# A quantised feed-forward layer: its gate's 16 bit rounding finished on VectorE, and the product with its maximum in one instruction

## The chip, the cores and the metric

The kernel is one program on one core of a Trainium2 chip. It runs a whole network of four layers from tokens to output in one launch. The metric is the device time of that launch in microseconds (us), median of several runs. The change touches one stage of it, the quantised feed-forward block of the second layer, which runs about 40% into the span.

## The reference, cut to what matters

```python
def act_qdq(x):                       # 16 bit, one scale for the whole tensor
    scale = jnp.maximum(jnp.max(jnp.abs(x)) / qmax, 1e-12)
    return jnp.clip(jnp.round(x / scale), -qmax - 1.0, qmax) * scale
def fixed_qdq_u16(x):                 # 16 bit, fixed scale 1/65536
    return jnp.clip(jnp.round(x * 65536.0), 0.0, 65535.0) / 65536.0
x = act_qdq(x)
up = act_qdq(x @ lpbq_dequant(w_up).T)
gate = act_qdq(x @ lpbq_dequant(w_gate).T)
sig = fixed_qdq_u16(jax.nn.sigmoid(gate))
gate = act_qdq(gate * sig)
o = act_qdq(gate * up)
return o @ lpbq_dequant(w_down).T
```

There are 1536 tokens (16 images of 96), 256 features and 768 hidden features. Each act_qdq needs the largest magnitude of a whole tensor before its first element can be rounded, so the five of them (X, UP, GATE, GATED, OUT) cut the stage into parts that cannot overlap freely.

## The kernel before

The stage is the function `quantised`. Hidden features lie on the 128 partitions, so `up` and `gate` are six tiles (HK1 = 6) of 128 x 1536 fp32 numbers each. Every engine has its own in-order program, written out by hand; semaphores (the `S.` signals) are the only link between engines, and a wait holds up all that stands behind it on its engine.

The parts, in order of time:

1. TensorE turns the weights (L2552 to L2558), VectorE quantises X. TensorE then makes 48 products of 128 x 384 (`PAIRS`: first all of up, then all of gate; six tiles of four chunks), ScalarE moves each from PSUM to SBUF (L2620), and VectorE takes its largest magnitude into `tops` (L2687). Behind some of gate's chunks the rounding of `up` is put in (ScalarE L2615, VectorE L2673). Eight PSUM banks let TensorE run up to eight products ahead of VectorE.
2. `scale_of` (L2654): VectorE reduces `tops` to one column (L2656), GpSimd takes the maximum over the partitions (partition_all_reduce, L2584), VectorE makes the scale and its reciprocal (L2663, L2665). ScalarE waits for that.
3. The gate loop, which the change rewrites. ScalarE rounds a tile by adding a large constant, 1.5 * 2^23 (`rounds`, L2615). VectorE takes the constant off and multiplies the scale back (`back`, L2673), which releases ScalarE (`sig_free`) to take the sigmoid into one of two buffers in xT (L2637) and to multiply by 65536 and add the constant (L2639). GpSimd takes the constant off and clips (L2593). VectorE multiplies gate by that (L2709), frees the buffer (`sig_used`), and reduces the tile to its largest magnitude (L2713). VectorE's program is two tiles behind: in turn m it does `back` of tile m and then the product and the maximum of tile m - 2. ScalarE's is one behind: `rounds` of tile m, then sigmoid and rounding of tile m - 1. Sigmoid k must wait until the product of tile k - 2 has freed its buffer.
4. `scale_of(GATED)`, then ScalarE rounds the six tiles, VectorE multiplies each by `up` (L2720) and reduces it (L2722); `scale_of(OUT)`, then rounding and `back` again, and TensorE makes the last products (L2575) as tiles come free.

TensorE has nothing to do in parts 2 to 4 until the last `back`. A `drain` on VectorE makes the next instruction wait for the one before it to be written.

Of the kernel before, what the change touches and what calls it, by code (L numbers as in the profile page):

```python
# [23 lines left out]
ALU = mybir.AluOpType  # L24
ACT = mybir.ActivationFunctionType
AX = mybir.AxisListType

P = 128
# [14 lines left out]
CHUNKS = 4  # L43
# [11 lines left out]
ROUND = 12582912.0  # L55
# [5 lines left out]
HK1 = HIDDEN1 // P  # L61
# [2459 lines left out]
def quantised(nc, core, ctx):  # L2521
# [3 lines left out]
    S = core  # L2525

    def sb(name, shape):
        return ctx.enter_context(nc.sbuf_tensor(name, shape, F32))
# [3 lines left out]
    up = sb("up", [P, HK1, TOKENS])  # L2532
    gate = sb("gate_act", [P, HK1, TOKENS])
    tops = sb("tops", [P, 2, HK1 * CHUNKS])
    scales = sb("scales", [P, 5, 4])
    wT = S.yT[:, :, :].rearrange("p m t -> p (m t)").rearrange("p (w k n) -> p w k n", w=2, k=DK)
    ps = core.ps
    ident = col(core, "ident")
    X, UP, GATE, GATED, OUT = range(5)
    for s in (S.product_ready, S.copied, S.top_ready, S.all_ready, S.scale_ready, S.moved, S.sig_ready, S.sig_free,  # L2540
              S.x_ready, S.slot_free[0], S.rounded_ready, S.part_rounded, S.sig_used):
        s.turns(0)
    PAIRS = [(w, m, c) for w in range(2) for m in range(HK1) for c in range(CHUNKS)]
    HALF_PAIRS = HK1 * CHUNKS
    BUFS = 2
# [5 lines left out]
    with nc.Block() as block:  # L2551
        @block.tensor  # L2552
        def _(pe):
# [8 lines left out]
            pe.wait_ge(S.x_ready.sem, S.x_ready.value(0, 1))  # L2562
            for n, (w, m, c) in enumerate(PAIRS):
                if n >= 8:
# [4 lines left out]
                last.then_inc(S.product_ready.sem, 1)  # L2569
            pe.wait_ge(S.top_ready.sem, S.top_ready.value(0, len(PAIRS)))  # L2570
            for k in range(HK1):
# [8 lines left out]
        @block.gpsimd  # L2580
        def _(pool):
            def scale(n):
                pool.wait_ge(S.all_ready.sem, S.all_ready.value(0, n + 1))
                nc.gpsimd.partition_all_reduce(scales[:, n, 1:2], scales[:, n, 0:1], P, bass.bass_isa.ReduceOp.max  # L2584
                                               ).then_inc(S.scale_ready.sem, 1)

            for n in (X, UP, GATE):
                scale(n)
            for m in range(HK1):

                sig = S.xT[:, m % BUFS, :]
                pool.wait_ge(S.part_rounded.sem, S.part_rounded.value(0, m + 1))
                nc.gpsimd.tensor_scalar(sig, sig, ROUND, 65535.0, ALU.subtract, ALU.min).then_inc(S.sig_ready.sem, 1)  # L2593
            for n in (GATED, OUT):
                scale(n)

        @block.scalar
        def _(act):
            for n in range(9):
                act.wait_ge(S.product_ready.sem, S.product_ready.value(0, n + 1))  # L2600
                for q in range(4):

                    w, rest = divmod(4 * n + q, 2 * HK1)
                    if w < 2:
                        a, k = divmod(rest, DK)
                        out = wT[:, w, k, a * P:(a + 1) * P]
                    else:
                        a, k = divmod(rest, HK1)
                        out = downT[:, k, a * P:(a + 1) * P]
                    last = nc.scalar.activation(out, ps[:, n % 4, q * P:(q + 1) * P], ACT.Copy)  # L2610
                last.then_inc(S.copied.sem, 1)

            def rounds(x, n):

                nc.scalar.activation(x, x, ACT.Identity, bias=rounding, scale=scales[:, n, 3:4]  # L2615
                                     ).then_inc(S.rounded_ready.sem, 1)

            for n, (w, m, c) in enumerate(PAIRS):
                act.wait_ge(S.product_ready.sem, S.product_ready.value(0, 9 + n + 1))
                nc.scalar.activation((up, gate)[w][:, m, c * CT:(c + 1) * CT], ps[:, n % 8, 0:CT],  # L2620
                                     ACT.Copy).then_inc(S.slot_free[0].sem, 1)
                done = n - HALF_PAIRS - 3
                if done >= 0 and done % 3 == 0 and done // 3 < HK1:
                    if done == 0:
                        act.wait_ge(S.x_ready.sem, S.x_ready.value(0, 2))
                    rounds(up[:, done // 3, :], UP)
            act.wait_ge(S.x_ready.sem, S.x_ready.value(0, 3))
            for m in range(HK1 + 1):
                if m < HK1:
                    rounds(gate[:, m, :], GATE)  # L2630
                if m >= 1:
                    k = m - 1
                    sig = S.xT[:, k % BUFS, :]
                    if k >= BUFS:
                        act.wait_ge(S.sig_used.sem, S.sig_used.value(0, k - BUFS + 1))
                    act.wait_ge(S.sig_free.sem, S.sig_free.value(0, k + 1))
                    nc.scalar.activation(sig, gate[:, k, :], ACT.Sigmoid)  # L2637
                    act.drain()
                    nc.scalar.activation(sig, sig, ACT.Identity, bias=rounding, scale=65536.0).then_inc(S.part_rounded.sem, 1)  # L2639
            act.wait_ge(S.x_ready.sem, S.x_ready.value(0, 4))  # L2640
            for m in range(HK1):
                rounds(gate[:, m, :], GATED)
            act.wait_ge(S.x_ready.sem, S.x_ready.value(0, 5))
            for m in range(HK1):
                rounds(gate[:, m, :], OUT)
            for c in range(CHUNKS):
                for m in range(DK):
                    n = 2 * c + m
                    act.wait_ge(S.product_ready.sem, S.product_ready.value(0, 9 + len(PAIRS) + n + 1))
                    nc.scalar.activation(S.yT[:, m, c * CT:(c + 1) * CT], ps[:, n, 0:CT], ACT.Copy)  # L2650

        @block.vector
        def _(dve):
# [17 lines left out]
            def back(x, n):  # L2671

                return nc.vector.tensor_scalar(x, x, ROUND, scales[:, n, 2:3], ALU.subtract, ALU.mult)  # L2673

            def wait_rounded(count):
                dve.wait_ge(S.rounded_ready.sem, S.rounded_ready.value(0, count))
# [6 lines left out]
            taken = 0  # L2683
            for n, (w, m, c) in enumerate(PAIRS):

                dve.wait_ge(S.slot_free[0].sem, S.slot_free[0].value(0, n + 1))
                nc.vector.tensor_reduce(tops[:, w, m * CHUNKS + c:m * CHUNKS + c + 1], (up, gate)[w][:, m, c * CT:(c + 1) * CT],  # L2687
                                        AX.X, ALU.max, apply_absolute_value=True).then_inc(S.top_ready.sem, 1)
                if n == HALF_PAIRS - 1:
                    dve.drain()  # L2690
                    scale_of(UP, tops[:, 0, :])
                    dve.sem_inc(S.x_ready.sem, 1)
                after = n - HALF_PAIRS - 6
                if after >= 0 and after % 3 == 0 and taken < HK1:
                    wait_rounded(UP0 + taken + 1)
                    back(up[:, taken, :], UP)
                    taken += 1
            dve.drain()
            scale_of(GATE, tops[:, 1, :])
            dve.sem_inc(S.x_ready.sem, 1)  # L2700
            for m in range(HK1 + 2):
                if m < HK1:
                    wait_rounded(GATE0 + m + 1)
                    back(gate[:, m, :], GATE).then_inc(S.sig_free.sem, 1)
                if m >= 2:

                    k = m - 2
                    dve.wait_ge(S.sig_ready.sem, S.sig_ready.value(0, k + 1))
                    nc.vector.scalar_tensor_tensor(gate[:, k, :], S.xT[:, k % BUFS, :], 1.0 / 65536.0, gate[:, k, :],  # L2709
                                                   ALU.mult, ALU.mult)  # L2710
                    dve.drain()
                    dve.sem_inc(S.sig_used.sem, 1)
                    nc.vector.tensor_reduce(tops[:, 0, k:k + 1], gate[:, k, :], AX.X, ALU.max, apply_absolute_value=True)  # L2713
            dve.drain()
            scale_of(GATED, tops[:, 0, 0:HK1])
            dve.sem_inc(S.x_ready.sem, 1)
            for m in range(HK1):

# [4 lines left out]
            dve.drain()  # L2723
            scale_of(OUT, tops[:, 1, 0:HK1], scales[:, GATED, 2:3])
            dve.sem_inc(S.x_ready.sem, 1)
            for m in range(HK1):
                wait_rounded(OUT0 + m + 1)
                back(gate[:, m, :], OUT).then_inc(S.moved.sem, 1)
    N = len(PAIRS)
    S.sig_used.close(HK1)  # L2730
    S.product_ready.close(9 + N + 2 * CHUNKS)
# [2 lines left out]
    S.all_ready.close(5)  # L2734
    S.scale_ready.close(5)
    S.moved.close(HK1)
    S.sig_ready.close(HK1)
    S.sig_free.close(HK1)
    S.part_rounded.close(HK1)
    S.rounded_ready.close(4 * HK1)  # L2740
# [249 lines left out]
```

## Time and profile before

| | before |
|---|---|
| median of 3 runs | 1662.85 us (1661.78 to 1664.48) |
| profiled execution, its own time | 1664.03 us |
| its span, first to last instruction | 1662.1 us |
| TensorE busy | 1165.8 us (70%) |
| VectorE busy | 866.3 us (52%) |
| ScalarE busy | 526.1 us (32%) |
| GpSimd busy | 283.4 us (17%) |

PE is TensorE's matmul, PEld its weight loads, DVE VectorE, ACT ScalarE, POOL GpSimd, SP SyncE; a name with q behind it (DVEq) is that engine's sequencer. Times in the rows are us from the start of the span. In a timeline a row is one instruction: its start, its duration, engine, line, operation, output and inputs, and in brackets how long its engine had been idle before it and what ended that.

### The profile page before, as it was taken

What the parts mean: (1) busy time and instruction counts of PE and PEld (TensorE: products, weight loads), DVE (VectorE), ACT (ScalarE), POOL (GpSimd) and SP (SyncE); (2) the same over time, 40 slices, a digit from 0 to 9 for tenths busy, and PEclk for the clock granted to TensorE, in tenths of its full rate; (3) what the DMA queues carried; (4) which work ended last, traced back from release to release, by engine and by line L of the source; (5) the groups of instructions that cost most, each with busy time, mean ns of one, the idle gap of its engine ahead of it and who ended that gap; (6) DMA issues with size and microseconds to landing.
All of it is one profiled execution on the core that took longest, in us unless ns stands there. A gap on an engine that the chain in (4) does not pass through costs nothing. (4 is left out here: it accounts for less than half of the span.)

```text
span 1662.1 us, 21227 instructions
## 1 busy us (share of the span) xinstructions
PE 1165.8 (70%) x7455; PEld 736.7 (44%) x7455; DVE 866.3 (52%) x1740; ACT 526.1 (32%) x934; POOL 283.4 (17%) x279
## 2 busy tenths in 40 slices
PE   6778874798377769305699888779866656209996
PEld 2444442565234445103355544545433333109996
DVE  1555556364544464675544444440355666516774
ACT  1343432132256444742222422232132221202331
POOL 0300100365100000350011111100011110271222
PEclk9588776799597779757677999879968787559998
DMA  4200006322200000000000000010000000225553
GB/s 166 77 1 0 0 1 247 143 80 60 76 1 1 1 1 0 0 0 0 15 1 1 0 0 0 3 60 10 1 1 1 0 0 1 71 76 154 170 147 82
DMA packets 25612, 68.49 MB, mean 41 GB/s; under 512 B 3776, under 2 KB 17064, under 8 KB 22784
## 3 DMA queue, kind: packets, MB, share of 16 engines
q1 hardware_dynamic: 15184, 46.86, 8.2%
q0 software_dynamic: 8864, 16.18, 4.2%
q10 hardware_dynamic: 1488, 4.45, 0.8%
q8 instruction: 46, 0.75, 0.2%
q14 instruction: 30, 0.25, 0.1%
HBM read 52.18 MB, written 18.32 MB: 42 GB/s over the span
## 5 line engine op out<-in xcount | busy, mean ns | idle before, releaser
L2575 PE MATMUL ps<-gate_act,downT 128*128 128x384 f32 x96 | 33.4, 513 | 89.2 <-DVE gate_act L2673 89.2
L1212 POOL TENSOR_TENSOR wide<-qT,con 128x192 f32<-128x192 f32 x64 | 42.3, 687 | 249.5 <-PE ps L693 121.0
L804 PE MATMUL ps<-oT,late_w 128*128 128x384 f32 x96 | 51.2, 707 | 38.0 <-DVEq L918 34.3
L2398 ACT ACTIVATE gelu_out<-ps 128x768 f32<-128x768 f32 x32 | 26.0, 813 | 162.8 <-PE ps L265 152.6
L378 PE MATMUL ps<-con,xn 96*128 96x96 f32 x192 | 32.7, 371 | 58.7 <-DVE xn L439 58.7
L678 PE MATMUL ps<-late_w,xc 128*96 128x512 f32 (+1 forms) x192 | 71.2, 524 | 2.9 <-DVE rot L870 2.6
L693 PE MATMUL ps<-wide,kT 64*96 64x384 f32 x256 | 63.4, 580 | 14.0 <-DVEq L918 11.6
L404 DVE TENSOR_TENSOR h<-ps,h 96x256 f32<-96x256 f32 x96 | 37.0, 391 | 67.4 <-PE ps L370 67.4
L727 PEld LDWEIGHTS ps<-vals,weights 96*96 96x96 f32 x512 | 55.1, 191 | 29.7 <-ACTq L1106 10.8
L2567 PE MATMUL ps<-xT,yT 128*128 128x384 f32 x192 | 63.9, 497 | 4.5 <-DVE xT L2673 4.5
L370 PE MATMUL ps<-con,yT 128*96 128x128 f32 (+1 forms) x224 | 49.1, 330 | 23.2 <-DVE h L404 10.0
L2575 PEld LDWEIGHTS ps<-gate_act,downT 128*128 128x128 f32 x96 | 19.3, 202 | 103.3 <-issue 91.8
L727 PE MATMUL ps<-vals,weights 96*96 96x64 f32 x512 | 59.3, 279 | 8.2 <-DVEq L953 8.2
L963 DVE RECIPROCAL recip<-ps 128x96 f32<-128x96 f32 x64 | 48.4, 756 | 31.8 <-PE ps L720 21.5
L702 PE MATMUL ps<-con,probs 96*96 96x96 f32 x256 | 36.6, 304 | 34.4 <-ACTq L1120 26.8
L2013 PE MATMUL ps<-expert_raw,x_turned 128*128 x124 | 60.4, 611 | 0.0
L2487 POOL DMA_INDIRECT total<-rows_made,row_owner x24 | 38.3, 1597 | 123.1 <-DVE rows_made L2449 118.2
L666 PE MATMUL ps<-xc,late_w 128*128 128x384 f32 x128 | 51.6, 556 | 10.5 <-DVEq L860 8.2
L378 PEld LDWEIGHTS ps<-con,xn 96*128 96x128 f32 x192 | 27.9, 204 | 64.2 <-DVE xn L439 61.2
L263 PE MATMUL ps<-w_parts,hidden_parts 128*128 128x256 f32 x192 | 55.2, 287 | 0.0
L948 DVE SCALAR_TENSOR_TENSOR weights<-ps,decay 96x768 f32<-96x768 f32 x32 | 30.5, 952 | 46.8 <-PE ps L693 45.0
L702 PEld LDWEIGHTS ps<-con,probs 96*96 96x96 f32 x256 | 29.3, 159 | 57.6 <-ACT probs L1097 39.8
(370 smaller groups left out, 2920.5 us busy)
## 6 DMA issues: line engine op xcount, KB each, us to landing
w_raw<-in_moe SPq DMA_DIRECT2D x16, 1024.0 KB, 5.0
expert_raw<-in_moe SPq DMA_DIRECT2D x8, 768.0 KB, 8.0
xb<-zeros POOLq DMA_DIRECT2D x8, 387.0 KB, 6.1
rows_in<-xb SPq DMA_DIRECT2D x8, 387.0 KB, 5.7
late_w<-in_att SPq DMA_DIRECT2D x1, 3072.0 KB, 26.4
rows_back<-made SPq DMA_DIRECT2D x8, 384.0 KB, 6.8
raw_w<-in_raw SPq DMA_DIRECT2D x1, 2304.0 KB, 17.0
expert_w<-in_moe SPq DMA_DIRECT2D x1, 2048.0 KB, 8.2
```

The lines of the kernel that those rows point to most:

```text
L263: nc.tensor.matmul(out, lhs[0], rhs[0], start=start, stop=False)
L370: last = nc.tensor.transpose(back[i % RING][0:rows, m * P:(m + 1) * P], yT[:, m, i * SEQ:i * SEQ + rows], ident)
L378: last = nc.tensor.transpose(forth[i % RING][:, m, :], xn[:, i % XN, m * P:(m + 1) * P], ident[0:SEQ, 0:SEQ])
L666: last = nc.tensor.matmul(bank(name, m)[0:width, 0:CT], lhs, rhs, start=k == 0, stop=k == k_parts - 1)
L678: last = nc.tensor.matmul(bank(name, b)[0:R, 0:width], lhs, rhs, start=k == 0, stop=k == k_parts - 1)
L693: last = nc.tensor.matmul(scores[slot(name)][0:R, b, :, :], stat_raw[half, m, g * R:(g + 1) * R], wide[half, g % 2, m, :, :], start=True, ...
L702: last = nc.tensor.transpose(turned[0:R, n // 4, n % 4, :], probs[:, u % PB, n, :], ident[0:R, 0:R])
L727: last = nc.tensor.matmul(sums[:, head, :], weights[:, u % WB, n, :], vals[:, g, at:at + WINDOW], start=True, stop=True)
L804: last = nc.tensor.matmul(bank(name, m)[:, 0:CT], wo[:, k, m * P:(m + 1) * P], oT[:, k, :], start=k == 0, stop=k == OK - 1)
L2013: last = nc.tensor.matmul(up_ps[t % 2], xp[:, t % 2, k, :], w, start=k == 0, stop=k == DK - 1)
L2567: last = nc.tensor.matmul(ps[:, n % 8, 0:CT], wT[:, w, k, m * P:(m + 1) * P], S.xT[:, k, c * CT:(c + 1) * CT], start=k == 0, stop=k == DK - 1)
L2575: last = nc.tensor.matmul(ps[:, 2 * c + m, 0:CT], downT[:, k, m * P:(m + 1) * P], gate[:, k, c * CT:(c + 1) * CT], start=k == 0, stop=k == ...
```

## The change

GpSimd's subtraction and clip (L2593) goes to VectorE, in front of the product. The product and the maximum of the gated tile become one instruction, `tensor_tensor_reduce`, which writes out = in0 * in1 * scale and the maximum of out beside it. It takes a maximum and not a largest magnitude. So `back` of the gate multiplies with the scale of turned sign, the sigmoid gets a factor of -1 for its input, and the maximum of the products is that of the negative gated values. The largest positive gated value is worked out from the largest gate, since x * sigmoid(x) grows with x where x is positive: VectorE also takes the plain maximum of each gate tile (`highest`), reduces the six to one column `top`, rounds it as the gate is rounded, ScalarE takes its sigmoid, VectorE rounds and multiplies it into a seventh column of `tops`. The last `back` multiplies with a turned scale to give the sign back.

```diff
+    highest = sb("highest", [P, HK1 + 3])
+    turned_scale = sb("turned_scale", [P, 2])
+    top, top_sig = highest[:, HK1:HK1 + 1], highest[:, HK1 + 1:HK1 + 2]
 # GpSimd
-            for m in range(HK1):
-                sig = S.xT[:, m % BUFS, :]
-                pool.wait_ge(S.part_rounded.sem, S.part_rounded.value(0, m + 1))
-                nc.gpsimd.tensor_scalar(sig, sig, ROUND, 65535.0, ALU.subtract, ALU.min).then_inc(S.sig_ready.sem, 1)
 # ScalarE
-                    nc.scalar.activation(sig, gate[:, k, :], ACT.Sigmoid)
+                    if k == 1:
+                        nc.scalar.activation(top_sig, top, ACT.Sigmoid)
+                    nc.scalar.activation(sig, gate[:, k, :], ACT.Sigmoid, scale=-1.0)
 # VectorE, loop over the products
+                if w == 1 and c == CHUNKS - 1:
+                    nc.vector.tensor_reduce(highest[:, m:m + 1], gate[:, m, :], AX.X, ALU.max)
 # VectorE, behind scale_of(GATE) and the signal to ScalarE
+            nc.vector.tensor_scalar(turned_scale[:, 0:1], scales[:, GATE, 2:3], -1.0, None, ALU.mult)
+            nc.vector.tensor_reduce(top, highest[:, 0:HK1], AX.X, ALU.max)
+            dve.drain()
+            nc.vector.tensor_scalar(top, top, scales[:, GATE, 3:4], ROUND, ALU.mult, ALU.add)
+            dve.drain()
+            back(top, GATE)
+            dve.drain()
 # VectorE, gate loop
-                    back(gate[:, m, :], GATE).then_inc(S.sig_free.sem, 1)
+                    nc.vector.tensor_scalar(gate[:, m, :], gate[:, m, :], ROUND, turned_scale[:, 0:1], ALU.subtract, ALU.mult
+                                            ).then_inc(S.sig_free.sem, 1)
-                    dve.wait_ge(S.sig_ready.sem, S.sig_ready.value(0, k + 1))
-                    nc.vector.scalar_tensor_tensor(gate[:, k, :], S.xT[:, k % BUFS, :], 1.0 / 65536.0, gate[:, k, :],
-                                                   ALU.mult, ALU.mult)
+                    sig = S.xT[:, k % BUFS, :]
+                    dve.wait_ge(S.part_rounded.sem, S.part_rounded.value(0, k + 1))
+                    nc.vector.tensor_scalar(sig, sig, ROUND, 65535.0, ALU.subtract, ALU.min)
+                    if k == 1:
+                        nc.vector.tensor_scalar(top_sig, top_sig, 65536.0, ROUND, ALU.mult, ALU.add)
+                        dve.drain()
+                        nc.vector.tensor_scalar(top_sig, top_sig, ROUND, 65535.0, ALU.subtract, ALU.min)
+                        dve.drain()
+                        nc.vector.scalar_tensor_tensor(tops[:, 0, HK1:HK1 + 1], top_sig, 1.0 / 65536.0, top, ALU.mult, ALU.mult)
+                    dve.drain()
+                    nc.vector.tensor_tensor_reduce(out=gate[:, k, :], in0=sig, in1=gate[:, k, :], op0=ALU.mult, op1=ALU.max,
+                                                   scale=1.0 / 65536.0, scalar=0.0, accum_out=tops[:, 0, k:k + 1])
                     dve.drain()
                     dve.sem_inc(S.sig_used.sem, 1)
-                    nc.vector.tensor_reduce(tops[:, 0, k:k + 1], gate[:, k, :], AX.X, ALU.max, apply_absolute_value=True)
-            scale_of(GATED, tops[:, 0, 0:HK1])
+            scale_of(GATED, tops[:, 0, 0:HK1 + 1])
 # VectorE, behind scale_of(OUT) and the signal to ScalarE
+            nc.vector.tensor_scalar(turned_scale[:, 1:2], scales[:, OUT, 2:3], -1.0, None, ALU.mult)
+            dve.drain()
-                back(gate[:, m, :], OUT).then_inc(S.moved.sem, 1)
+                nc.vector.tensor_scalar(gate[:, m, :], gate[:, m, :], ROUND, turned_scale[:, 1:2], ALU.subtract, ALU.mult
+                                        ).then_inc(S.moved.sem, 1)
```

## Rows read from the trace of the kernel before

**Rows 1.** Windows: length, busy PE, PEld, DVE, ACT, POOL (instructions), clock, DMA share.

```profile
649.00:679.00 30.00, 29.07 (x91) 16.82 (x89) 18.88 (x32) 19.94 (x29) 0.00 (x0) 1.00 0.00 1
...
679.00:740.00 61.00, 0.00 (x0) 0.00 (x0) 42.39 (x25) 29.19 (x20) 37.86 (x8) 0.53 0.00 0
...
767.00:801.00 34.00, 33.37 (x96) 19.29 (x96) 5.27 (x6) 10.61 (x13) 0.00 (x0) 0.93 0.00 0
```

**Rows 2.** Timeline, all engines, end of gate's products and the gate's scale.

```profile
674.11 1.20 DVE L2687 TENSOR_REDUCE tops<-gate_act 128x1 f32<-128x384 f32 x2 [0.45 <-ACT gate_act L2620]
...
676.52 1.01 DVE L2673 TENSOR_SCALAR up<-up,scales 128x1536 f32<-128x1536 f32 x1
...
678.63 0.55 DVE L2687 TENSOR_REDUCE tops<-gate_act 128x1 f32<-128x384 f32 x1 [0.64 <-ACT gate_act L2620]
679.27 0.18 DVE L2656 TENSOR_REDUCE scales<-tops 128x1 f32<-128x24 f32 x1
679.57 0.35 POOL L2584 PARTITION_ALL_REDUCE scales<-scales  x1 [30.60 <-DVEq L2657]
...
680.40 3.23 ACT L2615 ACTIVATE gate_act<-gate_act,con,scales 128x1536 f32<-128x1536 f32 x2 [1.81 <-DVEq L2666]
```

**Rows 3.** Timeline, VectorE and ScalarE, the first gate tiles.

```profile
682.11 1.02 DVE L2673 TENSOR_SCALAR gate_act<-gate_act,scales 128x1536 f32<-128x1536 f32 x1 [1.76 <-ACT gate_act L2615]
683.65 1.28 ACT L2637 ACT_TABLE_LOAD   x1
...
684.94 1.48 ACT L2637 ACTIVATE xT<-gate_act 128x1536 f32<-128x1536 f32 x1
...
687.98 1.65 ACT L2615 ACTIVATE gate_act<-gate_act,con,scales 128x1536 f32<-128x1536 f32 x1
...
689.54 1.47 ACT L2637 ACTIVATE xT<-gate_act 128x1536 f32<-128x1536 f32 x1
...
691.08 1.58 ACT L2639 ACTIVATE xT<-xT,con 128x1536 f32<-128x1536 f32 x1
692.56 1.65 ACT L2615 ACTIVATE gate_act<-gate_act,con,scales 128x1536 f32<-128x1536 f32 x1
```

**Rows 4.** Timeline, VectorE and ScalarE, the same loop later.

```profile
694.34 5.60 DVE L2709 SCALAR_TENSOR_TENSOR gate_act<-xT,gate_act 128x1536 f32<-128x1536 f32 x1
700.01 1.48 ACT L2637 ACTIVATE xT<-gate_act 128x1536 f32<-128x1536 f32 x1 [5.80 <-DVEq L2711]
...
701.73 1.01 DVE L2673 TENSOR_SCALAR gate_act<-gate_act,scales 128x1536 f32<-128x1536 f32 x1
702.66 1.75 DVE L2709 SCALAR_TENSOR_TENSOR gate_act<-xT,gate_act 128x1536 f32<-128x1536 f32 x1
...
704.53 1.75 DVE L2713 TENSOR_REDUCE tops<-gate_act 128x1 f32<-128x1536 f32 x1
```

**Rows 5.** GpSimd's two lines: instructions, duration ns min/median/max, first and last start.

```profile
L2593 POOL TENSOR_SCALAR xT<-xT x6: 5430/6190/6942, 688.2 to 725.8; 128x1536 f32<-128x1536 f32 x6
L2593 POOLq MODIFY_POOL_CONFIG  x2: 83/83/83, 679.9 to 679.9; - x2
...
L2584 POOLq MODIFY_POOL_CONFIG  x4: 11/11/11, 603.4 to 733.0; - x4
```

**Rows 6.** Timeline, all engines, the scale of the gated values.

```profile
736.44 0.16 DVE L2656 TENSOR_REDUCE scales<-tops 128x1 f32<-128x6 f32 x1
738.80 0.38 POOL L2584 PARTITION_ALL_REDUCE scales<-scales  x1 [6.11 <-issue]
739.21 0.15 DVE L2663 TENSOR_SCALAR scales<-scales 128x1 f32<-128x1 f32 x1 [2.62 <-POOL scales L2584]
...
739.67 9.46 ACT L2615 ACTIVATE gate_act<-gate_act,con,scales 128x1536 f32<-128x1536 f32 x6 [16.04 <-DVEq L2666]
```

**Rows 7.** Window at the start of the last products, columns as in rows 1.

```profile
767.00:769.00 2.00, 1.69 (x3) 1.11 (x4) 1.19 (x2) 2.00 (x2) 0.00 (x0) 0.50 0.00 0
```

**Rows 8.** Timeline, a 128x1 activation on ScalarE, in the stage behind.

```profile
802.76 0.20 ACT L270 ACTIVATE spare<-con 128x1 f32<-128x1 f32 x1
```

More of the change, by code:

```diff
@@ L2736, in quantised @@
     S.moved.close(HK1)
-    S.sig_ready.close(HK1)
     S.sig_free.close(HK1)
```

## The prediction

> **What bounds the kernel now.** I read the windows of the stage first. While gate's products are made TensorE is busy 29.07 of 30.00 us and sets the pace; in the 61 us behind it does nothing, and the last products fill their 34 us again [rows 1]. So the gate loop is a hole in TensorE's work, and every us of the chain through VectorE, ScalarE and GpSimd there is a us of the span. The stretch to shorten runs from the reduction that opens the gate's scale, 679.27 [rows 2], to the one that opens the scale of the gated values, 736.44 [rows 6]: 57.17 us.
>
> The timeline of the loop next. ScalarE, where nothing holds it, needs per tile 1.56 us for the rounding (687.98 to 689.54), 1.54 for the sigmoid (to 691.08) and 1.48 for the second rounding (to 692.56): 4.58 us [rows 3]. It is held instead: the sigmoid at 700.01 had been idle 5.80 us for a buffer [rows 4]. Behind that stands GpSimd: its six clips take 6.19 us each in the median, up to 6.94 [rows 5], and they hurt twice. A VectorE product that takes 1.75 us at 702.66 took 5.60 at 694.34 [rows 4], while GpSimd worked through its clips, the first of which began at 688.2 [rows 5]. Six tiles at 4.58 would be 27.5 us; the loop takes twice that.
>
> The line view of GpSimd last. Between clips and partition maxima it changes its configuration: twice for the clips (679.9), four times for the maxima, the last at 733.0 [rows 5]. The maximum behind that started only at 738.80, after 6.11 us of "issue", and 2.36 us after VectorE's reduction had begun [rows 6]; the gate's maximum, which followed another maximum, started 0.30 us after its reduction [rows 2].
>
> **The change part by part.**
>
> *The plain maximum of each gate tile*, six reductions of 128 x 1536 at 1.75 us (1.67 where the next follows at once, as the one at 704.53 would be after the row ahead of it; I use 1.67) [rows 4]. VectorE is busy 18.88 of 30.00 us in that window [rows 1], so 11.1 are free and five of them need 8.4. Their lag is gone before the end: behind the fifth come two chunk maxima (1.20 for a pair at 674.11), one `back` (1.01 at 676.52) and a further chunk maximum, which then wait on nothing, and the last chunk starts at 678.63 as before, having been idle 0.64 [rows 2]. TensorE runs eight banks ahead and does not feel it. The sixth stands behind the last chunk with no cover: +1.67 us. If VectorE fell behind for good it could be all six, +10.0; if some cover remained, 0. I take 1.67.
>
> *The small instructions behind the gate's scale.* Five of 128 x 1, about 0.23 us each with a drain (two of that size fill 739.21 to 739.67 [rows 6]): 1.1 us, beside ScalarE's first rounding of 1.65, whose signal is given ahead of them: 0. The turned scale behind OUT hides in the same way, and all multiplications by a turned scale cost what they did. Without the cover each chain would cost its own 1.1 and 0.23.
>
> *The gate loop.* VectorE per tile now: `back` 0.93 (701.73 to 702.66), the clip as the same form of instruction 1.02 [rows 3] with a drain 1.14, and the new product. The trace has no instruction that writes a product and its maximum. Product alone and maximum alone take 1.75 each [rows 4], and the fastest row of this size is 1.02, the slowest 5.60; I take 1.76, since both halves stream the same elements once, and 1.88 with drain and signal (702.66 to 704.53 is 1.87). Sum 3.95, below ScalarE's 4.58: ScalarE sets the pace. Its chain, all 1.67 late: first rounding at 682.07 (680.40 in rows 2), the third 7.58 later (680.40 to 687.98 [rows 2, 3], table load included), then a tile per 4.58. The fourth starts at 694.43, 0.20 more for the sigmoid of `top` [rows 8].
>
> Two places hold ScalarE. In tile 1 VectorE has three more small instructions, 0.69: `back` 3 starts 1.71 after the fourth rounding (as 680.40 to 682.11), 696.14, then 0.93 + 1.14 + 0.69 + 1.88 = 700.78 with the signal, and sigmoid 3 would have started at 694.43 + 4.58 + 1.56 = 700.57. It starts 0.27 late, with 0.06 for a signal. And at the end: call the start of the sixth rounding R = 694.43 + 2 x 4.58 + 0.27 = 703.86. VectorE turns tile 5 back from R + 1.71, then handles tile 3 until R + 5.66; ScalarE, which has no further tile to round, was ready for the last sigmoid at R + 4.58 and starts it at R + 5.72. Its rounding ends at R + 8.84. VectorE has done tile 4 by R + 8.68, so the last clip and product run from R + 8.90 to R + 11.92 = 715.78. Before: 736.44. Gain 20.66, the sixth reduction paid.
>
> *The scale of the gated values.* GpSimd has only maxima left in this stage, so the change of configuration at 733.0 should go, and the start fall from 2.36 to 0.30 us behind the reduction: gain 2.06, or 0 if it stays.
>
> *Nothing is late next.* The parts behind run on signals of these same engines. TensorE's clock had fallen to half, 1.2 GHz, by the end of the pause of 89 us (0.50 at 767 [rows 7]; mean 0.53 over its first 61 [rows 1]), so a pause of 66 ends at the same level and the last products keep their 33.4.
>
> Sum: 20.66 + 2.06 = 22.7 us, from 1664.03 of the profiled execution 1641.3. The median of the runs is 1.2 lower, which gives 1640.2. About 0.2% (3.3 us) is what can be told from no change.
>
> A rule that speaks against the change: the Trainium skill, "Vector Engine (DVE) Microarchitecture Reference", section "Points that are easy to get wrong", says that the instruction form with a scalar and two tensors runs at half throughput when both sources lie in SBUF and are not bf16, as no read port is left for the accumulator. Here that form with two fp32 sources takes 1.75 us for 1536 elements, no more than the one-source reduction [rows 4], so the trace disagrees as long as nothing is accumulated; with a maximum beside it no row here tells. The skill's "VectorE: DVE Perf Modes", section "Two Vector instructions with no wait between them", counts an instruction that also writes its accumulator as two; priced as the 0.15 us of the small row [rows 6], which is an estimate, three of the six would be on the path and the sum would be 1640.7.
>
> **The rivals.**
>
> *The product with its maximum runs at half speed.* The second half of the time of such a product is some 1.60 us of streaming (1.75 less the 0.15 of a 128 x 1 instruction [rows 4, 6]). VectorE then needs 3.36 for it, 3.95 + 1.60 = 5.55 a tile, and sets the pace: from `back` 2 at 680.40 + 1.67 + 7.58 + 1.71 = 691.36, four tiles of 5.55, 0.69, and two without `back` of 4.62, to 723.49. 7.7 lost, time 1647.9. For it: one instruction does two instructions' work. Against it: neither half alone is slower than one element per step.
>
> *The new instruction is as slow as the slowest row*, 5.60: a tile 7.79, 691.36 + 31.2 + 0.7 + 2 x 6.86 = 736.9, and with the 2.06 a gain of 1.6: no difference that can be measured, 1661.3. Against it: 5.60 was taken only beside GpSimd, which is gone.
>
> *Slower: VectorE pays a change of program at each use*, as GpSimd does between its two lines. Place: in front of each of the six new instructions, which alternate with others. Price: GpSimd's 6.11 us of issue [rows 6], so 1.76 + 6.11 = 7.87, a tile 10.06, and 691.36 + 40.2 + 0.7 + 2 x 9.13 = 750.6: 14.1 later than before, 12.1 with the 2.06, time 1674.9. It decides from about 6.4 us per instruction on ((1.6 + 3.3) / 6 more than 5.60). Against it: VectorE changes between kinds of instruction all through these rows within 0.1 us.
>
> *GpSimd's configuration stays, or VectorE falls behind over gate's products.* 2.06 less, or up to 8.3 less: 1642.3 to 1648.5. Against it: only maxima remain, and 11.1 us are free.
>
> **How the numbers follow.** Forecast 1640.2, chance 0.77. Half speed 1647.9, 0.11. Configuration or lag 0.06. No measurable difference 0.03. Slower by program changes 0.03. Faster is thus 0.94, same 0.03, slower 0.03. The forecast's own ends are the product at 1.02 (VectorE then waits only for ScalarE; 1.1 for the last buffer hold and 0.7 at the end gained: 1638.4) and three small accumulator reads and another 2 us of lag: 1643. With the half-speed case taken in, and 1 us below for the runs' spread, the range is 1637.0 to 1648.5, which leaves out under 0.1.
>
> **What would show it.** GpSimd without a clip, and the gated maximum starting some 0.3 us behind its reduction. ScalarE without a wait above 1.2 us between the first rounding and the last sigmoid, tiles 4.58 apart. The new instruction at 1.7 to 1.95 us. About 34.9 us from the gate's scale to that of the gated values instead of 57.17, the former 1.67 later. VectorE never late for TensorE's banks. The prediction is wrong if the new instruction takes over 2.5 us (VectorE then sets the pace), or if the stage behind gives back what is gained here.

## The result, and the profile after

The changed kernel takes 1635.63 us (median of 4, 1635.05 to 1637.18) against 1663.57 for the kernel before beside it; the ratio is 0.9835, interval 0.9818 to 0.9852. That is 27.9 us faster, where 22.7 were forecast (1640.2, range 1637.0 to 1648.5): the right way, but faster than the range allowed.

The gate's scale and the gate loop after the change, from the timeline of all engines (columns as in [rows 2 to 4]):

```profile
676.79 1.09 DVE L2687 TENSOR_REDUCE tops<-gate_act 128x1 f32<-128x384 f32 x2
...
677.80 1.74 DVE L2694 TENSOR_REDUCE highest<-gate_act 128x1 f32<-128x1536 f32 x1
679.61 0.18 DVE L2656 TENSOR_REDUCE scales<-tops 128x1 f32<-128x24 f32 x1
679.91 0.35 POOL L2587 PARTITION_ALL_REDUCE scales<-scales  x1 [32.24 <-DVEq L2657]
...
680.75 3.23 ACT L2613 ACTIVATE gate_act<-gate_act,con,scales 128x1536 f32<-128x1536 f32 x2 [3.46 <-DVEq L2666]
...
694.56 1.47 ACT L2637 ACTIVATE xT<-gate_act 128x1536 f32<-128x1536 f32 x1
...
699.13 1.47 ACT L2637 ACTIVATE xT<-gate_act 128x1536 f32<-128x1536 f32 x1
...
705.84 1.76 DVE L2728 CUSTOM_DVE_ANT_0 gate_act<-xT,gate_act 128x1536 f32<-128x1536 f32 x1
707.52 0.08 DVE L2728 DVE_READ_ACCUMULATOR2_ANT tops<- 128x1 f32 x1
707.67 1.48 ACT L2637 ACTIVATE xT<-gate_act 128x1536 f32<-128x1536 f32 x1 [0.85 <-DVEq L2730]
...
713.83 0.16 DVE L2656 TENSOR_REDUCE scales<-tops 128x1 f32<-128x7 f32 x1 [0.17 <-issue]
714.12 0.35 POOL L2587 PARTITION_ALL_REDUCE scales<-scales  x1 [33.85 <-DVEq L2657]
```

The sigmoids follow each other at ScalarE's own pace (694.56 to 699.13: 4.57), with one hold of 0.85 before the last, where one of 5.80 stood in [rows 4]. From the gate's scale to that of the gated values it is 34.22 us (679.61 to 713.83) instead of 57.17, and GpSimd's maximum starts 0.29 behind its reduction instead of 2.36 [rows 6]. The lines of GpSimd's maxima and of the new instruction (columns as in [rows 5]):

```profile
L2587 POOL PARTITION_ALL_REDUCE scales<-scales x5: 350/350/375, 608.2 to 738.0; - x5
L2587 POOLq MODIFY_POOL_CONFIG  x2: 11/11/11, 602.4 to 602.5; - x2
```

```profile
L2728 DVE CUSTOM_DVE_ANT_0 gate_act<-xT,gate_act x6: 1757/1758/1760, 692.0 to 711.9; 128x1536 f32<-128x1536 f32 x6
L2728 DVE DVE_READ_ACCUMULATOR2_ANT tops<- x6: 81/83/84, 693.7 to 713.6; 128x1 f32 x6
```

Only the two configurations ahead of X's maximum are left of the six. The product with its maximum takes 1.758 us, as long as either half alone [rows 4], and 0.083 for the read of the maximum.

Where the difference of the two spans lies is read from TensorE's timeline. Each fence has the first product of up and the first of the last products, the first fence for the kernel before, the second for the changed one.

```profile
614.21 2.44 PE L2567 MATMUL ps<-xT,yT 128*128 128x384 f32 x4 [4.48 <-DVE xT L2673]
...
767.32 33.37 PE L2575 MATMUL ps<-gate_act,downT 128*128 128x384 f32 x96 [89.25 <-DVE gate_act L2673]
```

```profile
612.92 2.79 PE L2570 MATMUL ps<-xT,yT 128*128 128x384 f32 x5 [4.20 <-DVE xT L2673]
...
742.22 33.47 PE L2578 MATMUL ps<-gate_act,downT 128*128 128x384 f32 x96 [65.46 <-DVE gate_act L2748]
```

| us | before | after | difference |
|---|---|---|---|
| start to the first product of up | 614.2 | 612.9 | 1.3 |
| first product of up to first of the last products | 153.1 | 129.3 | 23.8 |
| from there to the end of the span | 894.8 | 891.8 | 3.0 |

23.8 us were saved in the stage. 1.3 lie ahead of it, where both programs compute the same, and 3.0 behind it. In the part behind, the largest piece is 16 products in the third layer's attention, 1.5 of the 3.0. Here are TensorE's timeline of the kernel before and its windows (columns as in [rows 1]):

```profile
1027.78 0.49 PE L737 MATMUL ps<-con,scaled 96*128 96x96 f32 x4
1030.79 0.58 PE L737 MATMUL ps<-con,scaled 96*128 96x96 f32 x4 [2.51 <-ACT oT L1125]
1032.02 8.35 PE L804 MATMUL ps<-oT,late_w 128*128 128x384 f32 x16 [0.66 <-ACT oT L1125]
```

```profile
1026.00:1031.11 5.11, 2.60 (x13) 1.29 (x11) 1.28 (x2) 2.43 (x5) 0.00 (x0) 1.00 0.00 0
1031.11:1032.02 0.91, 0.26 (x3) 0.01 (x2) 0.00 (x0) 0.49 (x1) 0.00 (x0) 0.50 0.00 0
1034.00:1037.00 3.00, 3.00 (x6) 1.67 (x5) 0.00 (x0) 0.00 (x0) 0.00 (x0) 0.50 0.00 0
1037.00:1040.00 3.00, 3.00 (x9) 1.48 (x7) 0.00 (x0) 0.58 (x1) 0.00 (x0) 0.84 0.00 0
```

The same of the changed kernel:

```profile
1002.57 0.49 PE L737 MATMUL ps<-con,scaled 96*128 96x96 f32 x4
1005.58 0.52 PE L737 MATMUL ps<-con,scaled 96*128 96x96 f32 x4 [2.52 <-ACT oT L1125]
1006.76 6.83 PE L804 MATMUL ps<-oT,late_w 128*128 128x384 f32 x16 [0.66 <-ACT oT L1125]
```

```profile
1001.00:1006.21 5.21, 2.59 (x13) 1.16 (x11) 1.28 (x2) 2.30 (x6) 0.00 (x0) 1.00 0.00 0
1006.21:1006.76 0.55, 0.00 (x0) 0.01 (x1) 0.00 (x0) 0.42 (x1) 0.00 (x0) 0.50 0.00 0
1009.00:1013.00 4.00, 4.00 (x13) 2.34 (x12) 0.00 (x0) 0.58 (x1) 0.00 (x0) 0.92 0.00 0
```

Both programs pause for the same 2.5 us and in both the granted clock falls to its lower level, 1.2 GHz. In the kernel before it is still there from 1034 to 1037 and the 16 products take 8.35 us; in the changed one its mean from 1009 on is 0.92 and they take 6.83. Work and waits are the same; the clock is not. It does not fall at the same place either: in the kernel before at 1031.11, while the four products at 1030.79 still run and 0.91 us ahead of the 16, in the changed one at 1006.21, when those four are over and 0.55 ahead.

### The profile page after: what moved, and what is told of

Its sections match the earlier page's. It is cut to its first block and busy times, and to the rows that moved or that the text cites. A ratio compares the mean times of both kernels' runs of the same rounds, so it can differ in the third digit from the quotient of the medians.

```text
span 1634.1 us, 21250 instructions
## 1 busy us (share of the span) xinstructions
PE 1156.9 (71%) x7455; PEld 731.2 (45%) x7455; DVE 857.1 (52%) x1760; ACT 526.3 (32%) x935; POOL 246.5 (15%) x273
## 5 line engine op out<-in xcount | busy, mean ns | idle before, releaser
L378 PEld LDWEIGHTS ps<-con,xn 96*128 96x128 f32 x192 | 27.9, 204 | 64.3 <-DVE xn L439 61.2
L720 PE MATMUL ps<-weights,vals 96*32 96x96 f32 x1024 | 39.8, 281 | 21.0 <-DVE oT L965 19.9
```

The source lines that it names most:

```text
L378: last = nc.tensor.transpose(forth[i % RING][:, m, :], xn[:, i % XN, m * P:(m + 1) * P], ident[0:SEQ, 0:SEQ])
```

## The experiments

**The same kernels again.** No edit.

> The changed kernel once more, unaltered, timed in five rounds against the kernel before. Known so far: in the two traces the stage itself became 23.7 us shorter (from the products of up and gate to the last products), 1.3 us of difference had come up ahead of the stage and 3.0 us came up behind it, 28.0 in all; the medians differ by 27.9. Theory A (TensorE's clock falls to its lower level at other moments when the stages behind begin at other times; the part behind the stage is a real and repeatable gain): the difference of the medians stays at 27 to 29 us. Theory B (the 4 us outside the stage are the scatter of single executions): with more runs the difference goes to 23.7 plus or minus 1.5. Theory C (the change of the program itself, its layout or its other instructions, makes stages elsewhere faster): 27 to 29 us, and the same 4 us outside the stage in each profile.

Measured: 1636.36 us (5 executions, 1635.19 to 1638.45) against 1663.14, ratio 0.9839 (0.9826 to 0.9853). Its trace has 129.3 in the stage and 891.6 behind it, as the first, and 612.7 ahead. The difference is 26.8, just under the 27 to 29 of theories A and C and over the 22.2 to 25.2 of B.

> The kernel before, unaltered, as a measure of what single executions and single profiles scatter by. All theories: the ratio is 1.000 within its interval. Theory B expects its profile to differ from the first profile of the same kernel by 2 to 4 us summed over the stages outside the feed-forward block, with places where TensorE's clock falls in the one and not in the other; theories A and C expect less than 1 us of such differences.

Measured: ratio 1.0001 (0.9992 to 1.0011). Its trace has 612.9 ahead of the stage, as the changed kernel's, and 895.2 behind, as the first profile's 894.8. So the 1.3 us ahead are scatter between executions of one program, and the 3.0 behind are not: they come back each time. Theory B is right for the first and wrong for the second. Without the 1.3, the stage and the part behind make 26.8, the difference of the second comparison. The scatter ahead is larger than these two pairs show: in the twelve traces with nothing added ahead of the stage, that part takes 611.4 to 615.0.

**Delays.** Idle reductions ahead of the scale of the gated values, 13 first:

```diff
+            for _ in range(13):
+                dve.drain()
+                nc.vector.tensor_reduce(highest[:, HK1 + 2:HK1 + 3], up[:, 0, :], AX.X, ALU.max)
             dve.drain()
             scale_of(GATED, tops[:, 0, 0:HK1 + 1])
```

> The changed kernel with 13 idle reductions of 128 x 1536 on VectorE (1.75 us and a drain, about 1.83 each, 23.8 us) put in between the last gated tile and the scale of the gated values, so that all that follows begins as late as it did before the change, behind a pause of TensorE of about 89 us. It computes the same. If the gain were all in the stage and nothing but scatter outside it (theory B): 1635.6 + 23.8 = 1659.4 less the 4 us that would be scatter, thus anything from 1659 to 1663. Theory A (the 3 us behind the stage come from where the clock falls, which goes by when the stages begin): the stages behind take their old time again, 1662 to 1664. Theory C (the program's layout or instructions elsewhere): the 4 us stay gained, 1659 to 1660, with the stages behind as fast as in the changed kernel.

Measured: 1663.04 us, ratio 0.9999 (0.999 to 1.0008). A delay of 23.8 us (the stage 153.1 again) cost 26.7 against 1636.36. The last products start at 767.33 and the stages behind take 894.8, as in the kernel before; the 16 products take 8.44. With the changed program in place, the gain behind the stage is gone as soon as these stages begin at the old time. That refutes theory C, by which the gain would have stayed.

The delay had brought back the long pause of TensorE too. The next run is to set the two apart (A1 the start, A2 the pause): the same 13 reductions, on xT, ahead of `scale_of(X, x)`.

> The changed kernel with the same 13 idle reductions (23.7 us) at another place: on VectorE at the start of the feed-forward block, ahead of the scale of X, where TensorE has nothing else to do either. The last products then start as late as they did before the change (about 767 us), but behind the short pause of TensorE (66 us), not the long one (89). With the delay inside the long pause the time was 1663.0, 26.7 above the changed kernel and 3 us more than the delay. Theory A1 (what the stages behind take goes by the time at which they begin): again 3 us more than the delay, 1663 plus or minus 1, with the loss in the attention behind. Theory A2 (it goes by the length of TensorE's pause): the stages behind are as fast as in the changed kernel, 1660.

Measured: 1658.95 us (0.9968, 0.9959 to 0.9978), the number of neither theory, since the delay itself was worth only 21.6 (32.01 us instead of 10.45 from VectorE's last wait ahead of X's scale to the first product of up): it covered most of the 2.75 us for which VectorE had waited for GpSimd at X's scale. So the trace is read instead. TensorE's first of the last products in this run, with its 16 products, and then in the run with the fusion alone (below), which happens to begin at the same time behind a long pause:

```profile
764.64 1.62 PE L2578 MATMUL ps<-gate_act,downT 128*128 128x384 f32 x2 [65.46 <-DVE gate_act L2751]
...
1028.53 8.38 PE L804 MATMUL ps<-oT,late_w 128*128 128x384 f32 x16 [0.66 <-ACT oT L1125]
```

```profile
764.80 1.61 PE L2578 MATMUL ps<-gate_act,downT 128*128 128x384 f32 x2 [86.84 <-DVE gate_act L2751]
...
1028.46 8.46 PE L804 MATMUL ps<-oT,late_w 128*128 128x384 f32 x16 [0.66 <-ACT oT L1125]
```

Pauses of 65 and 87 us, starts 0.2 us apart, and the same slow products; from there to the end 893.7 and 893.6. The changed kernel has the same short pause and fast products. So the length of the pause does not decide it, and A2 is refuted; a shift with the short pause kept is enough for the slow case. Two shorter delays, 6 reductions and 2:

> The changed kernel with 6 instead of 13 idle reductions between the last gated tile and its scale: 10.9 us later. Theory A1 or A2 with a gradual loss: 1636.4 + 10.9 + 1.4 = 1648.7. Either theory with a loss in steps, at places where TensorE's clock falls or does not: anything between 1645 and 1651, and in the trace a stretch of the attention at the lower clock that the changed kernel does not have, or the other way round. No effect outside the stage: 1647.3.

Measured: 1651.72 us (0.9924, 0.9907 to 0.9941), in the trace the start at 755.3, then 897.3: more than behind any later start. The loss is not gradual in the delay. Nor is it the same in each execution: two of the four, the traced one among them, took 1654.5 and 1654.6 (mean granted clock 0.801 and 0.804), the other two 1648.5 and 1648.9 (0.808 and 0.809), so the median stands between two groups and 897.3 belongs to the slower one.

> The changed kernel with two idle reductions (3.6 us) between the last gated tile and its scale, so that the last products start at 745.8 to 747. From there to the end it took 891 to 892 us where they started at 740.3 to 742.2, and 897 where they started at 749.8 and 755.3. If that goes by the time at which the stages begin, it is one of the two here or lies between, with the two stretches of the third layer's attention (18.0 and 17.7 in the fast case, 19.6 and 18.7 in the slow one) as the first to show it: 1640.0 if all is fast, 1642 to 1645 if slow. If it goes with the program instead, this program being the changed kernel's but for two instructions, 1640.

Measured: 1641.27 us (0.9861, 0.9846 to 0.9876), between the two numbers expected; in the trace, which is of the slowest of the four executions (1642.88), the start at 746.5, then 894.6. The stretches named were as fast as in the changed kernel (the 16 products take 6.83), and another was slow: in the fourth layer's attention the clock is at its lower level for most of 7 us where the changed kernel keeps the higher one. The windows of this run come first, then those of the same stretch of the changed kernel:

```profile
1321.00:1325.00 4.00, 3.90 (x36) 2.68 (x37) 3.03 (x6) 0.00 (x0) 0.00 (x0) 0.50 0.00 0
1325.00:1328.00 3.00, 3.00 (x13) 1.19 (x15) 0.00 (x0) 0.07 (x1) 0.00 (x0) 0.56 0.00 0
```

```profile
1317.10:1321.10 4.00, 3.88 (x56) 2.40 (x60) 3.05 (x6) 0.20 (x1) 0.00 (x0) 1.00 0.00 0
1321.10:1324.10 3.00, 3.00 (x36) 1.93 (x28) 1.75 (x3) 0.85 (x2) 0.00 (x0) 1.00 0.00 0
```

All traces by start of the last products, with the time from there to the end of the span:

| start, us | to the end, us | kernel |
|---|---|---|
| 740.3, 740.7 | 891.0, 891.7 | the further version, twice |
| 740.7, 742.0, 742.2 | 891.7, 891.6, 891.8 | changed, three times |
| 746.5 | 894.6 | 2 reductions |
| 749.8 | 897.0 | clip alone |
| 755.3 | 897.3 | 6 reductions |
| 764.6, 764.8 | 893.7, 893.6 | early delay; fusion alone |
| 765.9, 767.3, 767.3 | 895.2, 894.8, 894.8 | before, twice; 13 reductions |

Starts within 0.5 us of each other give times within 0.8 us of each other, also where one stands behind the short pause and the other behind the long one (764.6 and 764.8); the best and the worst are 6 us apart. But the start, counted from the span's beginning, is not the cause itself. The changed kernel's three starts are 1.5 us apart and the times behind them agree to 0.3 us; 764.8 and 765.9 are only 1.1 apart and their times differ by 1.6.

For the 16 products the traces show what goes with the fast and the slow case: where the clock's fall lies against the work. In six traces it falls 0.51 to 0.56 us ahead of the first of the 16, when the four products before them are over, and the 16 take 6.82 to 6.84 us: the changed kernel three times, the further version twice, and the 2 reductions. In the other seven it falls 0.68 to 1.02 us ahead, when those four are not yet over, and the 16 take 8.29 to 8.46. No trace lies between. That is a match in 13 traces and not an experiment on the place itself. Why a shift puts the fall at one place or the other is not settled, and the other stretches are not sorted in this way here.

**The parts of the change.** The clip on VectorE, with the old product and the old maximum:

```diff
-                nc.gpsimd.tensor_scalar(sig, sig, ROUND, 65535.0, ALU.subtract, ALU.min).then_inc(S.sig_ready.sem, 1)
+                    dve.wait_ge(S.part_rounded.sem, S.part_rounded.value(0, k + 1))
+                    nc.vector.tensor_scalar(sig, sig, ROUND, 65535.0, ALU.subtract, ALU.min)
+                    dve.drain()
```

> One part of the change alone: the clip moves from GpSimd to VectorE, in front of the old product and the old reduction to the largest magnitude; no instruction that does both, no turned sign, no plain maximum of the gate tiles. VectorE then needs per tile 0.93 for back, 1.07 for the clip with a drain, 1.87 for the product and 1.75 for the maximum, 5.6 us, and sets the pace instead of ScalarE (4.58). My theory: from the third back at about 688.4 (1.6 earlier than in the changed kernel, as the exposed plain maximum is gone) four tiles of 5.6 and two without back of 4.7 end at about 720.2, against 713.8 in the changed kernel, so 1642 us: most of the gain comes from the move off GpSimd alone. The rival, that the fusion of product and maximum is what gains and that the clip only changes its engine: 1655 to 1660.

Measured: 1646.02 us, ratio 0.9853 with a wide interval (0.980 to 0.9905), since one of four executions took 1625.19 at a mean granted clock of 0.820, against 0.806 and 0.807 in the others; that one has no trace. The trace is of the slowest of the four, 1648.56. In it VectorE sets the pace: two turns of its program are

```profile
695.26 1.01 DVE L2668 TENSOR_SCALAR gate_act<-gate_act,scales 128x1536 f32<-128x1536 f32 x1
696.18 0.95 DVE L2705 TENSOR_SCALAR xT<-xT 128x1536 f32<-128x1536 f32 x1
697.21 1.76 DVE L2707 SCALAR_TENSOR_TENSOR gate_act<-xT,gate_act 128x1536 f32<-128x1536 f32 x1
699.09 1.75 DVE L2711 TENSOR_REDUCE tops<-gate_act 128x1 f32<-128x1536 f32 x1
700.76 1.01 DVE L2668 TENSOR_SCALAR gate_act<-gate_act,scales 128x1536 f32<-128x1536 f32 x1
```

5.50 us apart, without a gap. The six products all take 1.76 us here: the rows of 5.60 have gone with the clip on GpSimd. The stage takes 135.5, so this half alone gives 17.6 of the 23.8. 1642 was forecast and the median is 4 more; the traced execution, 6.6 above 1642, has 897.0 behind the stage, 5 more than the changed kernel, and 1.4 more ahead of it.

The fusion alone: `tensor_tensor_reduce`, turned sign and plain maxima as in the change, the clip left on GpSimd.

> The other part alone: product and maximum in one instruction, with the turned sign and the plain maxima, but the clip stays on GpSimd. My theory: GpSimd's clips of 5.4 to 6.9 us each stay the pace, and VectorE's product still has to wait for its turn beside them, so the loop takes 50 to 56 us instead of 57.2, the exposed plain maximum costs 1.6, and the change of configuration of 2.1 stays: 1657 to 1664. The rival, that fusion is what gained: below 1650.

Measured: 1659.04 us (0.9956, 0.9932 to 0.9981), as my theory had it; two of its ten executions took 1643.3 and 1644.4, at clocks of 0.817 and 0.819 against 0.802 to 0.805, untraced. The stage takes 150.7, a gain of 2.4. The new instruction meets the same obstacle as the old product, and the slow rows are back with the clip on GpSimd:

```profile
L2595 POOL TENSOR_SCALAR xT<-xT x6: 5370/5465/5956, 689.7 to 725.3; 128x1536 f32<-128x1536 f32 x6
...
L2731 DVE CUSTOM_DVE_ANT_0 gate_act<-xT,gate_act x6: 1759/3572/5611, 696.1 to 731.6; 128x1536 f32<-128x1536 f32 x6
```

17.6 and 2.4 are 20.0 of 23.8: the fusion is worth 6.2 once the clip has gone (135.5 less 129.3), where VectorE is the one that is waited for.

**A further version**, from the waits that the changed kernel still shows: the last tile's plain maximum and the work on `top` behind the first turn-back, the sigmoid's table ahead of the wait for the gate's scale, four sigmoid buffers.

```diff
-    BUFS = 2
+    BUFS = 4
+    buffers = [S.xT[:, 0, :], S.xT[:, 1, :], S.yT[:, 0, :], S.yT[:, 1, :]]
...
+            load_table(nc, core, ACT.Sigmoid)
             act.wait_ge(S.x_ready.sem, S.x_ready.value(0, 3))
...
-                if w == 1 and c == CHUNKS - 1:
+                if w == 1 and c == CHUNKS - 1 and m < HK1 - 1:
...
+                if m == 0:
+                    nc.vector.tensor_reduce(highest[:, HK1 - 1:HK1], gate[:, HK1 - 1, :], AX.X, ALU.max)
```

> The changed kernel with three waits taken away that its trace shows: the plain maximum of the last gate tile and the work on the largest gate move behind the first turn-back, where VectorE is idle (1.6 us off the chain); the table for the sigmoid is loaded ahead of the wait for the gate's scale (1.3); four buffers for the sigmoid instead of two, so that the last one does not wait (0.85, of which some is lost again as VectorE then ends last). From the chain: the scale of the gated values starts 3.1 us earlier. Same stages behind: 1633.3 against 1636.4. If what the stages behind take goes by the time at which they begin (A1), 2 us more or less than that.

Measured: 1633.08 us (0.982, 0.9806 to 0.9833), the stage 126.1. Beside the changed kernel on one chip:

> The further version (the last gate tile's plain maximum behind the first turn-back, sigmoid table ahead of the wait, four sigmoid buffers) once more, beside the changed kernel on the same chip. Its chain is 3.2 us shorter in the traces, with the stages behind as fast (891.0 and 891.7): 1633.1, 3.2 less than the changed kernel, with intervals that no longer touch. Rival: the two differ by less than 1.5 us and the first comparison was scatter.

Measured: 1632.48 us (0.9807, 0.9794 to 0.9821) against 1634.93 (0.9839, 0.9825 to 0.9852) for the changed kernel. In the traces the stage is 3.2 us shorter both times; the medians differ by 2.5 where 3.2 were expected, and the intervals just do not touch. The changed kernel itself, expected at 1636.4 plus or minus 0.7, came out 0.8 below that range; its trace has 611.4 ahead of the stage and 891.7 behind it.

## Why the prediction was wrong

The step that failed is "Nothing is late next". It let the stages behind take their old time, because their work and their signals are the same, and it looked at TensorE's clock only at the start of the last products. That part held (33.47 us for them, 33.37 before). But 264 us later, with the same work, the clock came back sooner, and the stages behind took 3.0 us less. The delays show that this comes from the shift of these stages and not from the length of the pause; for the 16 products it goes with the place at which the clock falls against the work. The range did not hold it, and had 1 us below for scatter, where the time ahead of the stage alone scatters by 3.6 between traces. With 3.0 less the forecast would have been 1637.2; the other 1.1 of the repeated gain of 26.8 is the stage, below, and the rest of the first 27.9 is scatter.

The sum for the stage was 22.7 against 23.8 measured. By its terms:

- The sixth plain maximum, 1.67: right. From the first product of up to the gate's scale it is 1.63 longer (66.69 against 65.06). VectorE's lag over gate's products was gone in time.
- The chain of the loop, 34.84: measured 34.22. ScalarE's pace, the table load and the start were right to 0.01. The hold of 0.27 in tile 1 was not there: from 694.56 to 699.13, where it should have stood, is just the pace. The sigmoid of `top` took 0.10 of ScalarE's time where I had 0.20, and the last hold and the end together were 0.24 shorter. My 0.06 to 0.12 for each signal and drain was a little too much, each time on the same side.
- GpSimd's configuration, 2.06: measured 2.07.
- Not in the sum: a wait of 0.42 "issue" of VectorE in the kernel before, in the loop behind, did not come back, which is 0.4 more:

```profile
757.53 1.75 DVE L2722 TENSOR_REDUCE tops<-gate_act 128x1 f32<-128x1536 f32 x1 [0.42 <-issue]
```

The new instruction, for which no row spoke, took what I had chosen, 1.76. Of the two rules weighed, the one of the Trainium skill's "Vector Engine (DVE) Microarchitecture Reference" ("Points that are easy to get wrong"), half throughput for want of a read port, did not set the time of this instruction: 1.758 us with two fp32 sources and a maximum. The trace names it a custom instruction, so whether that section means it at all is not shown. That of the Trainium skill's "VectorE: DVE Perf Modes" ("Two Vector instructions with no wait between them"), a second instruction for the accumulator, agrees with the 0.083 us row. It starts before the main one's time is over (707.52 against 705.84 + 1.76), so it adds next to nothing.

Of the rivals, half speed, 5.60 us and a change of program at each use are refuted by that row; the lag and the configuration by the two terms above. That the move off GpSimd is the larger part was in the prediction's argument only, and the two runs of the parts show it: 17.6 alone against 2.4.

## What to carry to other kernels

An elementwise instruction on GpSimd can cost in three ways: by its own time (5.4 to 6.9 us here), by what VectorE's instructions take beside it (5.60 us instead of 1.76), and by the configuration that it changes for what follows on GpSimd (2.07 us). Read the maximum of a line's durations beside its minimum. Fuse on the engine that sets the pace, and first make sure which one that is: the same fusion was worth 2.4 us and 6.2 us. In a kernel whose TensorE pauses often, a shift of some us can change how long unchanged stages take, here over a range of 6 us, as the clock falls and comes back at other places in their work. A range for a change should hold that much beyond its own sum, and a shifted copy (a delay of known length) tells it from the change itself.

## What the runs showed of the hardware

The same stages with the same work took 891 to 897 us, by how far a change or a delay ahead of them had shifted them, and not in proportion to the shift. In the one stretch that was followed in all 13 traces, 16 products took 6.82 to 6.84 us where TensorE's clock had fallen 0.51 to 0.56 us ahead of them, and 8.29 to 8.46 where it had fallen 0.68 to 1.02 us ahead. VectorE's products of 128 x 1536 took up to 5.6 us in the two programs with the clip on GpSimd and 1.76 in every instance where the clip was on VectorE. Beyond that, single executions of two of the kernels were 15 to 21 us faster than the others at a mean granted clock higher by about 0.014; no trace shows where.
